# Masked scores in PSUM with row maxima subtracted by TensorE, and two layer norms multiplied by a diagonal, in an eight-core attention and expert kernel

## What was changed

- Masked scores are written back into PSUM and the maxima, negated, are read from there. TensorE adds each maximum by a matmul of the identity with the maxima broadcast over 32 keys; GpSimd's subtraction goes. ScalarE takes the exponential from PSUM.
- The residual rows and the bias of the output are added behind that, between and after the maxima.
- The query bias is added before the keys are spread, no longer between the keys and the transposes.
- One split of a weight chunk goes from VectorE to GpSimd.
- For f0 and f1 the rows are centred while GpSimd makes the inverse root; VectorE then makes a diagonal of it, and a matmul of the rows with the diagonal does what the transpose did.

```diff
-        LO_ENGINE = [["PPDP", "PPPP", ""], ...
+        LO_ENGINE = [["PPPP", "PPPP", ""], ...
 @block.tensor
-            pe.matmul(m_ps[:, 0, 0:CTX0], wq_t, ctx0_t, start=True, stop=True).then_inc(kp_mm, 1)
-            warm(3)
+            pe.matmul(m_ps[:, 1, 0:CTX0], wq_t, ctx0_t, start=True, stop=True).then_inc(kp_mm, 1)
+            pe.wait_ge(ld_rows, 16)
+            pe.wait_ge(pool_consts, 3)
+            for t in range(TILES):
+                pe.matmul(q_bank[t], rows_sb[:, 2 * P:3 * P], ones_row[:, 0:P], start=True, stop=False)
+            warm(2)
             pe.wait_ge(spread_done, 1)
             spread_keys(0)
-            pe.wait_ge(kp_done, 1)
-            pe.wait_ge(ld_rows, 16)
-            pe.wait_ge(pool_consts, 3)
-            for t in range(TILES):
-                pe.matmul(q_bank[t], rows_sb[:, 2 * P:3 * P], ones_row[:, 0:P], start=True, stop=False)
...
             turn_rows("q0", q_turn_bank)
             spread_keys(1)
+            pe.wait_ge(kp_done, 1)
...
-            warm(4, acc_ps[:, 0:TOK])
+            warm(2)
...
+            def less_max(u):
+                pe.wait_ge(max_done, u + 1)
+                pe.matmul(score_bank[u], ident, less_row_max[:, u // 2, 8 * (u % 2):8 * (u % 2) + 8].unsqueeze(2).broadcast_to((P, 8, KEYS)),
+                          start=False, stop=True, skip_group_check=True).then_inc(shift_done, 1)
+
+            def rows_ahead(t):
+                pe.wait_ge(exp_done, t + 1)
+                pe.matmul(xa_bank[t], ident, x_in[:, t, :], start=True, stop=False)
+                pe.matmul(xa_bank[t], ones_row[:, 0:P], rows_sb[:, 0:P], start=False, stop=False)
+
             pe.wait_ge(ld_first, 16)
-            for t in range(TILES):
-                pe.wait_ge(mask_done, t + 1)
-                pe.matmul(xa_bank[t], ident, x_in[:, t, :], start=True, stop=False)
-                pe.matmul(xa_bank[t], ones_row[:, 0:P], rows_sb[:, 0:P], start=False, stop=False)
+            for u in range(3):
+                warm(1)
+                less_max(u)
+            rows_ahead(0)
+            less_max(3)
+            rows_ahead(1)
             warm(2)
...
+            def turn_scaled(name):
+                for t in range(TILES):
+                    pe.wait_ge(xn_of[name], TILES + t + 1)
+                    pe.matmul(rows_bank[t], xn[name][:, t, :], sigma_diag[:, t, :], start=True, stop=True).then_inc(xnt_mm[name], 1)
-            turn_rows("f0", rows_bank)
+            turn_scaled("f0")
...
-            turn_rows("f1", rows_bank)
+            turn_scaled("f1")
             warm(2)
+            pe.wait_ge(x2_done, TILES)
 @block.scalar
             def exponentials(u):
                 act.wait_ge(shift_done, u + 1)
-                tile = probs[:, u // 2, unit_cols(u)]
-                act.activation(tile, tile, ACT.Exp, scale=SCALE0).then_inc(exp_done, 1)
+                act.activation(probs[:, u // 2, unit_cols(u)], score_bank[u], ACT.Exp, scale=SCALE0).then_inc(exp_done, 1)
 @block.vector
             def masked_scores(u):
-                dve.tensor_tensor(probs[...], score_bank[u]..., keep..., ALU.mult)
+                tile = score_bank[u].rearrange("p (q n) -> p q n", q=2)
+                dve.tensor_tensor(tile, tile, keep..., ALU.mult)
             def row_maxima(u):
-                dve.tensor_reduce(row_max[...], by_key(probs[...]), AX_X, ALU.max)
+                dve.tensor_reduce(less_row_max[...], by_key(score_bank[u]), AX_X, ALU.max, negate=True)
...
-            split_low(dve, 0, 0, 2, wlo_dve)
...
+            def rows_centred(name, t, source):
+                dve.tensor_scalar(xn[name][:, t, :], source, mv[name][:, t, 0:1], None, ALU.subtract).then_inc(xn_of[name], 1)
+            def sigma_diagonal(name, t):
+                dve.wait_ge(rstd_of[name], 1)
+                dve.tensor_scalar(sigma_diag[:, t, :], ident, rstd[name][:, t:t + 1], None, ALU.mult).then_inc(xn_of[name], 1)
-            rows_and_norm("f1", value1_mm, x2_bank, lambda: keep_rows(x2, x2_bank, x2_done))
+            rows_stats("f1", value1_mm, x2_bank)
+            for t in range(TILES):
+                rows_centred("f1", t, x2_bank[t])
+            keep_rows(x2, x2_bank, x2_done, [0])
+            for t in range(TILES):
+                sigma_diagonal("f1", t)
+            keep_rows(x2, x2_bank, x2_done, [1])
 @block.gpsimd
-            for u in range(UNITS):
-                pool.wait_ge(max_done, u + 1)
-                pool.tensor_tensor(tile, tile, row_max[...].unsqueeze(2).broadcast_to((P, 8, KEYS)), ALU.subtract).then_inc(shift_done, 1)
             split_low(pool, 0, 0, 0, wlo_pool)
-            scale_weights(pool, 0, 0, 1)
+            split_low(pool, 0, 0, 1, wlo_pool)
+            scale_weights(pool, 0, 0, 2)
             inverse_sigma("f0")
-            less_high(pool, 0, 0, 1, wlo_pool)
+            less_high(pool, 0, 0, 2, wlo_pool)
```

More of the change, by code:

```diff
@@ L170, in build_program @@
         probs, probs_t = sb("probs", [P, TILES, 512]), sb("probs_t", [P, TILES, 512])
-        row_max = sb("row_max", [P, TILES, 16])
+        less_row_max = sb("less_row_max", [P, TILES, 16])
         den_inv, o_rows, o_t = sb("den_inv", [P, TILES, 16]), sb("o_rows", [P, TILES, P]), sb("o_t", [P, TILES, P])
@@ L183, in build_program @@
         weighted_rows0 = (weighted[:, 0, :], weighted[:, 1, :], xchi[:, :, :].rearrange("p e t -> p (e t)").bitcast(F32))
+        sigma_diag = weighted[:, 0, 0:TILES * P].rearrange("p (t d) -> p t d", t=TILES)
         xc = weighted[:, :, :].rearrange("p h (e t) -> p (h e) t", e=2)
@@ L248, in build_program @@
         whi_done = [[sem(f"whi{y}_{k}") for k in range(3)] for y in (0, 1)]
-        LO_ENGINE = [["PPDP", "PPPP", ""], ["DDDPP", "DDDPP", "PPDDD"]]
+        LO_ENGINE = [["PPPP", "PPPP", ""], ["DDDPP", "DDDPP", "PPDDD"]]
         wlo_dve, wlo_pool = ([[sem(f"wlo_{e}{y}_{k}") if e in LO_ENGINE[y][k] else None for k in range(3)] for y in (0, 1)] for e in "DP")
@@ L450, in _ @@
                     mm = pe.matmul(score_bank[u][:, i % 2 * P:(i % 2 + 1) * P], q_t[:, h, :, :].rearrange("p g l -> p (g l)"),
-                                   kblock[:, h, :, :].rearrange("p c j -> p (c j)"), start=True, stop=True)
+                                   kblock[:, h, :, :].rearrange("p c j -> p (c j)"), start=(i % 2 == 0), stop=True, skip_group_check=True)
                 mm.then_inc(score_mm, 1)
-            pe.wait_ge(ld_first, 16)
-            for t in range(TILES):
-                pe.wait_ge(mask_done, t + 1)
+            def less_max(u):
[4 more added lines that the diff above has]
+                pe.wait_ge(exp_done, t + 1)
                 pe.matmul(xa_bank[t], ident, x_in[:, t, :], start=True, stop=False)
                 pe.matmul(xa_bank[t], ones_row[:, 0:P], rows_sb[:, 0:P], start=False, stop=False)
+            pe.wait_ge(ld_first, 16)
+            for u in range(3):
[4 more added lines that the diff above has]
+            rows_ahead(1)
             warm(2)
@@ L762, in _ @@
             act.wait_ge(kp_mm, 1)
-            act.activation(kp_t[:, :], m_ps[:, 0, 0:CTX0], ACT.Identity, bias=wq_b).then_inc(kp_done, 1)
+            act.activation(kp_t[:, :], m_ps[:, 1, 0:CTX0], ACT.Identity, bias=wq_b).then_inc(kp_done, 1)
             def key_blocks(half, parts):
@@ L977, in masked_scores @@
                 dve.wait_ge(score_mm, u + 1)
-                dve.tensor_tensor(probs[:, u // 2, unit_cols(u)].rearrange("p (q n) -> p q n", q=2), score_bank[u].rearrange("p (q n) -> p q n", q=2),
+                tile = score_bank[u].rearrange("p (q n) -> p q n", q=2)
+                dve.tensor_tensor(tile, tile,
                                   keep[:, :].unsqueeze(1).broadcast_to((P, 2, P)), ALU.mult).then_inc(mask_done, 1)
@@ L982, in row_maxima @@
                 dve.wait_ge(mask_done, u + 1)
-                dve.tensor_reduce(row_max[:, u // 2, 8 * (u % 2):8 * (u % 2) + 8], by_key(probs[:, u // 2, unit_cols(u)]), AX_X,
-                                  ALU.max).then_inc(max_done, 1)
+                dve.tensor_reduce(less_row_max[:, u // 2, 8 * (u % 2):8 * (u % 2) + 8], by_key(score_bank[u]), AX_X, ALU.max,
+                                  negate=True).then_inc(max_done, 1)
             masked_scores(0)
@@ L1013, in _, with rows_stats @@
                                   inv.unsqueeze(3).broadcast_to((P, 4, 4, HD0)), ALU.mult).then_inc(o_done, 1)
-            split_low(dve, 0, 0, 2, wlo_dve)
-            def rows_and_norm(name, summed, banks, meanwhile):
+            def rows_stats(name, summed, banks):
                 for t in range(TILES):
@@ L1026, in rows_and_norm, with keep_rows @@
                 norm_eps(name, slice(0, TILES))
[L1027 to L1032, removed]
-                    dve.tensor_copy(xs[:, t, :], banks[t]).then_inc(kept, 1)
-            rows_and_norm("f0", out_mm, xa_bank, lambda: None)
+            def rows_centred(name, t, source):
[3 more added lines that the diff above has]
```

(19 more changed lines are left out.)

## The computation

```python
# x (4, 512, 128), ctx (4, 32, 128), mask (512, 32); four blocks, each x = x + block(layernorm(x))
def L0_xattn_ref(q, k, v, attn_mask, wq_w, wq_b, out_w, out_b):      # 16 heads of 8
    qp, kp, vp = (a @ wq_w.T + wq_b for a in (q, k, v))              # k = v = ctx
    scores = einsum('bqd,bkd->bqk', qh, kh) / sqrt(8)
    scores = where(attn_mask == -inf, 0.0, scores)                   # set to 0, not to -inf
    ctx = einsum('bqk,bkd->bqd', softmax(scores), vh)
    return ctx @ out_w.T + out_b
x = x + L0_xattn_ref(layernorm(x), ctx, ctx, mask, ...)
x = x + L0_ffn_ref(layernorm(x), ...)     # 32 experts of 64, 6 picked in groups, one shared
x = x + L1_xattn_ref(layernorm(x), ctx, ...)     # 16 heads of 64, scores clipped
x = x + L1_ffn_ref(layernorm(x), ...)     # 4 live experts of 704, 2 picked
```

## Where the time went without the edit

| what | before |
|---|---|
| time, median of 3 runs | 89.92 us (89.25 to 90.38) |
| profiled execution, its own time | 90.03 us |
| its span on the slowest core (core 0) | 88.5 us |
| spans of cores 0 to 7 | 88.5, 88.5, 88.4, 88.2, 87.5, 87.2, 87.7, 88.4 us |
| granted clock of cores 0 to 7 | 0.961, 1.0, 1.0, 0.981, 1.0, 1.0, 1.0, 0.961 |
| busy, share of the span | TensorE 89%, VectorE 67%, GpSimd 61%, ScalarE 58% |
| chain that ended last | TensorE 67%, VectorE 13%, issue 9%, ScalarE 4%, GpSimd 2% |

### Its profile

How to read it: one execution, slowest core, us unless ns; L and a number is a source line. 1 busy time by engine, 2 the same in 40 slices (tenths; PEclk the granted TensorE clock), 3 DMA queues, 4 the chain that set the end, 5 groups by cost and what they waited for, 6 DMA issues and landing times.

```text
span 88.4 us, 2332 instructions; the slowest of 8 cores (87.2 to 88.5 us)
## 1 busy us (share of the span) xinstructions
PE 78.8 (89%) x619; PEld 58.7 (66%) x619; DVE 59.3 (67%) x175; ACT 51.2 (58%) x110; POOL 54.1 (61%) x63
## 2 busy tenths in 40 slices
PE   2999894978998999999998999979998999999960
PEld 1447772732786878888786668735866877768940
DVE  2284969784577599889726298654679969975410
ACT  2317923477699899200077447895969395854400
POOL 6031357897999996895003035089999296899900
PEclk9999999999999999999999999999999999999999
DMA  0979998999997200890690000000000000000001
GB/s 9 259 193 242 299 315 279 334 316 324 331 349 296 93 0 0 265 386 13 189 438 26 0 0 0 0 0 7 0 0 4 0 11 0 0 0 0 7 0 59
DMA packets 3102, 11.14 MB, mean 126 GB/s; under 512 B 489, under 2 KB 1042, under 8 KB 2578
## 3 DMA queue, kind: packets, MB, share of 16 engines
q1 hardware_dynamic: 2946, 10.84, 37.3%
q10 hardware_dynamic: 144, 0.15, 0.6%
HBM read 10.86 MB, written 0.13 MB: 124 GB/s over the span
## 4 chain that ended last, share of the span: by engine, by line
PE 67%; DVE 13%; issue 9%; ACT 4%; POOL 2%; DVEq 1%; ACTq 0%; POOLq 0%
PE acc_ps L582 10%; PE up_ps L555 6%; PE acc_ps L398 5%; PE up_ps L557 5%; PE up_ps L556 5%; PE acc_ps L590 3%; PE acc_ps L592 2%; PE acc_ps L591 2%; PE up_ps L468 2%; PE m_ps L428 2%; PE m_ps L569 2%; DVE probs L978 2%; POOL rstd_f L1263 2%; PE up_ps L671 2%; PE gate_ps L527 2%
## 5 line engine op out<-in xcount | busy, mean ns | idle before, releaser
L329 POOL TENSOR_TENSOR w_raw<-w_raw,weight_scale 128x512 f32<-128x512 f32 (+1 forms) x13 | 15.2, 1173 | 0.8 <-ACT w1hi L752 0.8
L1307 POOL TENSOR_TENSOR hid_lo<-wkv_sb,hid_hi 128x512 f16<-128x512 f32 x10 | 12.1, 1237 | 3.0 <-ACT hid_hi L816 3.0
L1142 DVE SCALAR_TENSOR_TENSOR wkv_sb<-up_ps,silu 128x512 f32<-128x512 f32 (+1 forms) x12 | 7.8, 662 | 3.0 <-PE up_ps L557 3.0
L816 ACT ACTIVATE hid_hi<-wkv_sb 128x512 f16<-128x512 f32 x10 | 6.3, 628 | 5.5 <-DVE wkv_sb L1142 5.5
L582 PE MATMUL acc_ps<-wkv_sb,w_raw 128*128 128x256 f32 x38 | 9.5, 384 | 0.0
L336 POOL TENSOR_TENSOR w0lo<-w_raw,w0hi 128x512 f16<-128x512 f32 (+1 forms) x7 | 8.6, 1226 | 0.9
L398 PE MATMUL acc_ps<-zeros 128*128 128x512 f16 (+1 forms) x29 | 9.1, 442 | 0.0
L752 ACT ACTIVATE w1hi<-w_raw 128x512 f16<-128x512 f32 (+1 forms) x15 | 8.7, 646 | 0.0
L336 POOL TENSOR_TENSOR w1lo<-w_raw,w1hi 128x640 f16<-128x640 f32 (+1 forms) x6 | 8.2, 1364 | 0.9
L582 PEld LDWEIGHTS acc_ps<-wkv_sb,w_raw 128*128 128x128 f32 x38 | 6.7, 190 | 1.1 <-issue 0.3
L317 DVE SCALAR_TENSOR_TENSOR w1lo<-w_raw,w1hi 128x512 f16<-128x512 f32 x9 | 7.2, 819 | 0.0
(11 more groups left out here) (283 smaller groups left out, 217.8 us busy)
## 6 DMA issues: line engine op xcount, KB each, us to landing
w_raw<-w_gate SPq DMA_DIRECT2D x1, 1408.0 KB, 16.9
w_raw<-w_up SPq DMA_DIRECT2D x1, 1408.0 KB, 5.8
w_raw<-w_down SPq DMA_DIRECT2D x1, 1408.0 KB, 5.7
wkv_sb<-wkv SPq DMA_DIRECT2D x1, 1024.0 KB, 9.7
w_raw<-w_gate SPq DMA_DIRECT2D x3, 256.0 KB, 6.1
w_raw<-w_up SPq DMA_DIRECT2D x1, 576.0 KB, 11.3
w_raw<-w_down SPq DMA_DIRECT2D x1, 576.0 KB, 13.5
w_raw<-w_up SPq DMA_DIRECT2D x2, 256.0 KB, 11.8
```

What stands on the lines that cost most here:

```text
L329: engine.tensor_tensor(raw[:, cols], raw[:, cols], weight_scale[:, :].broadcast_to((P, cols.stop - cols.start)), ALU.mult).then_inc(scaled, 1)
L1142: done = dve.scalar_tensor_tensor(hid[:, r, 0:w], factor, COMB * (SW if n in FLOAT_STEPS else 1.0), silu[:, step_of(n)[1], 0:w], op0=ALU.m ...
L1307: pool.tensor_tensor(hid_lo[:, n % RING, :], hid[:, n % RING, :], hid_hi[:, n % RING, :], ALU.subtract).then_inc(lo_done, 1)
```

## A guess before measuring

VectorE's masking and reducing was taken to set the pace where the change acts. Query bias -0.5, residual rows +1.2, reduction gap -0.5, norms -0.2 sum to 0.0, give or take 0.8, at full clock: 89.7 us, range 88.6 to 90.8.

## Measured

The edit cost 5.8% of the run time.

The changed kernel takes 95.06 us (median of 4 runs, 94.80 to 95.45), the kernel before 90.15 in the same comparison: a ratio of 1.058, 95% interval 1.049 to 1.068. It is slower by 4.9 us; the forecast was 89.7, within 88.6 to 90.8. The profiled execution took 95.13 us, its slowest core, core 5, 93.6 (before 88.5).

What follows compares the result with a forecast made beforehand.

Steps and rivals of the forecast that it cites:

- the pair of diagonals ahead of each expert layer: Norms f0 and f1: a diagonal of about 0.3 us replaces 0.42, a matmul the transpose; 0.1 to 0.2 us saved over both.
- That TensorE would keep its clock through the attention: Attention, values: clock given back to cores 0, 3 and 7; a core whose clock fell takes some 1 us less.
- The prediction's reading that the fallen clock of before did not set the slowest core: Whole span: cores 1 and 2 kept clock 1.0 yet took 88.5 and 88.4 us, so regained clock alone shortens nothing.
- The residual rows behind the maxima: Attention, between maxima and values: values start some 1.7 us after the last reduction instead of 0.5; 1.2 us lost.
- Its bonus of up to 0.5: Attention, masking: VectorE's gap between reductions closes once GpSimd is away, winning back up to 0.5 us.
- The query bias first: Start, ahead of the transposes: the query bias leaves the chain on every core, gaining 0.5 us at most.

## Afterwards

### Why the prediction was wrong

The forecast was no change (89.7 us); the kernel went from 90.15 to 95.06.

**The main cause is the pair of diagonals ahead of each expert layer.** The prediction gave each about 0.3 us, in place of a 0.42 us scaling, and booked 0.1 to 0.2 us saved over both norms. That is the step that failed: it left out that GpSimd can hold up the diagonals. As an instruction the diagonal does take 0.28 us, but it starts just behind GpSimd's inverse root, and GpSimd goes straight on with 1.1 to 1.3 us instructions on the weights. Each diagonal at the first norm (f0) ended about 0.1 us after one of those: 2.30 us for the two. At the second norm (f1) the first was held (1.19 us), and the second, which started in a gap between two GpSimd instructions, took 0.27. From the variances of the norm to the second f16 copy of its rows (`xhi`) the step grew by 1.73 us at f0, and to the first copy at f1 by 0.94. With GpSimd held still until the diagonals were made, and nothing else altered, both took 0.48 us together and the time fell to 92.69. With the norms as before it was 92.60, and with the norms' change alone on the kernel before 93.13 against 90.23. So the norms cost 2.5 to 2.9 of the 4.9 us, the clock's share below among them, and all but about 0.1 us of what they add goes when GpSimd stands still. The Trainium skill's page "SBUF — State Buffer", section "Who interferes with whom", says that VectorE and GpSimd share one pair of ports, that a `tensor_scalar` can enter a two-port mode which takes it, and that whichever of the two issues first has the pair for its whole instruction while the other blocks. The held diagonals of this trace agree with it: each started behind a GpSimd instruction and ended 0.1 us after that one's end.

The kernel before escaped this with the same engines equally busy: its scaling read the rows from PSUM. On core 1 of before the two scalings took 0.73 us together while a 1.15 us GpSimd instruction ran:

```profile
22.03 1.15 POOL L336 TENSOR_TENSOR w0lo<-w_raw,w0hi 128x512 f16<-128x512 f32 x1
22.16 0.73 DVE L926 TENSOR_SCALAR xn_f<-gate_ps,mv_f,rstd_f 128x128 f32<-128x128 f32 x2 [0.94 <-POOL rstd_f L1263]
```

The change moved the centring, which reads PSUM, off the path, and put on it an instruction from SBUF to SBUF. The Trainium skill's page "VectorE: DVE Perf Modes", section "Mode 2×_2P — use both read ports for one tensor", keeps that mode to operands in SBUF, which would tell the two cases apart; the traces show the outcome (0.73 us unheld, 2.30 held), not the mode.

**The clock.** That TensorE would keep its clock through the attention was right: 1.00 from 17.0 to 18.2 us where it had been 0.50 on core 0 of before. What the prediction lacked is that behind the wait for the diagonals (0.96 and 0.75 us idle) it fell to 0.50 further down, somewhere between 25 and 31 us, on seven of eight cores. On core 5 that cost 0.42 us to the first SiLU and 0.59 in the stretch behind. With warm matmuls in the gaps the clock held and both went, though the diagonals were as late; the time fell only by 0.34, within its uncertainty. The idle time does not decide it alone: the eighth core, core 6, had the same two waits, kept its clock and took 92.7 us with a start as late as core 5's (93.6). The prediction's reading that the fallen clock of before did not set the slowest core fits: core 1 started masking 1.3 us later than core 0, at full clock, and both took 88.5 us.

**The residual rows behind the maxima.** The prediction booked 1.2 us lost. The values started 1.82 later, as the rows of the first tile were still running when the last reduction ended and kept the last maximum's matmul waiting for 0.52 us; 0.45 came back up to the output matmuls, net 1.37: mechanism right, size near. Its bonus of up to 0.5, if VectorE's gap between two reductions closed once GpSimd no longer subtracts, stood in the sum in full and did not come: the gap is 0.53 us as before. That is a second step that failed. With the rows' matmuls moved behind the values, these started 1.1 us earlier and the output 0.5 later: TensorE has hardly any idle time there, and the order does not win the loss back.

**The query bias first.** Booked as 0.5 us gained. On the luckiest cores of the runs with the bias early the first mask did come 0.5 earlier (9.57 against 10.14 us). On the last core it came at 11.58 in the changed kernel, as before (11.59), and as late as 12.21 in the others: the bias's matmuls now wait for its row to land and start as late as 5.86 us, and TensorE ran at about half pace at the start (0.77 us for a matmul of 0.46) on 26 of 40 cores against 3 of 24. Since the slowest core counts, the gain came to nothing, and by the ratios it turned into a loss. With the bias put back on the kernel with the norms as before, the ratio to before went from 1.028 to 1.014, some 1.3 us. But the two were measured on different chips, the intervals nearly touch (1.022 and 1.021), and the last core's first mask moved by 0.6: the size is not settled.

**What the halves do to each other.** With the norms as before, the rest of the change cost 2.4 us. About 0.6 of that lies in none of the prediction's terms: in the last expert layer a VectorE instruction that took 0.43 us on six of eight cores before took 0.98 on all eight, where it started behind a GpSimd instruction and no longer just ahead of it, and the stretch around it took 28.49 us instead of 27.91. In the changed kernel it took 0.43 again, so this stretch adds nothing to the 4.9. No run tested this place by itself.

In the prediction's form, the sum was -0.5 + 1.2 - 0.5 - 0.2 = 0.0. For the matched pair of cores (core 1 of before and core 5 after, both masking from 11.6 us) it reads 0.05 + 1.82 - 0.45 + 1.73 + 0.94 + 1.01 = 5.1: the start of the masks and the attention, the late diagonals at f0 and f1, and the clock. The bias isn't in it, as core 1 of before started just as late.

### What to carry to other kernels

Before an operation goes onto the path of VectorE, look at where its operands lie and at what GpSimd runs in that moment: an SBUF-to-SBUF `tensor_scalar` of 0.28 us cost up to 1.3 here, and its delay shows as duration, not as idle time. Fillers such as a residual sum are free only while TensorE waits; ask what becomes of them when the work around them moves. A wait put early in the program is paid by the core whose transfer lands last, and that is the core that counts.

### What the runs showed of the hardware that was not expected

- At the start of a run TensorE is slow on every core: its first zero matmuls (128x512, f16) follow each other every 0.43 us, and every 0.23 from 17 us on in the changed kernel. On most cores of the kernels with the query bias early the slow pace (0.77 against 0.46 us for the same pair of 128 x 128 f32 matmuls) lasted to between 9 and 13 us. The views print a clock of 1.00 for that time, where the trace has no record of the clock; a 1.00 ahead of the first record is no measurement. Nothing here shows why some cores stay slow for longer: of the cores that waited for the row of biases some did and some not (core 0 of the changed kernel waited and took 0.46), and others did without that wait.
- The same VectorE instruction on operands in SBUF took 0.43 us when it started 0.04 us ahead of a GpSimd instruction, and 0.98 when it started 0.34 behind one.
- VectorE's mask took 0.43 us writing into PSUM and 0.42 writing into SBUF, the reduction 0.42 from either.
- A 0.53 us gap ahead of the second reduction stood in both kernels at the same place of VectorE's program, with GpSimd subtracting or not.
